# A two-layer decoder on one core: where GpSimd clears semaphores, and which engine adds the gate's bias

### What is the reference?

```
def _L1_ffn_ref(x, gate_w, gate_b, w1, b1, w3, b3, w2, b2, sw1, sb1, sw3, sb3, sw2, sb2):
    xf = x.reshape(-1, DIM)                         # 1792 x 256
    logits = xf @ gate_w + gate_b                   # 1792 x 16
    scores = softmax(logits, axis=-1)
    top_vals, top_idx = top_k(scores, 2)
    cw = (one_hot(top_idx, 16) * top_vals[..., None]).sum(axis=1)
    h = einsum('td,edh->teh', xf, w1) + b1
    g = einsum('td,edh->teh', xf, w3) + b3
    y = einsum('teh,ehd,te->td', silu(h) * g, w2, cw) + cw @ b2
    z = silu(xf @ sw1 + sb1) * (xf @ sw3 + sb3) @ sw2 + sb2
    return y + z
...
x = layernorm(x + L1_attn(x))
x = layernorm(x + L1_xattn(ctx, x))
x = layernorm(x + L1_ffn(x))
```

### What was edited?

The three early stages no longer share one scope. Constants and the first two attentions put their semaphores into a scope `opening`, which GpSimd clears in the third stage, behind its first memset (56 semaphores). The third stage puts its own into a scope `middle`, which GpSimd clears in the block of the expert tiles, where it has nothing else to do (63 semaphores). The block between the third stage and the routing is gone. The semaphore of the feed-forward's weights and a new one join the list that is cleared at the end of the program (62 in place of 60).

The gate's bias is loaded as 112 equal rows in place of one, the product with the ones is dropped, and VectorE adds the bias to all of `raw` (112 x 256 elements, one instruction) before the softmax.

```diff
+    def borrowed(self, stack, keep=False):
+        before = self.scope, self.in_scope
+        self.scope, self.in_scope = stack, []
+        yield self.in_scope
+        self.scope, self.in_scope = before
+        if not keep:
+            stack.close()
...
+    k.gate_b = k.sb(stack, "gate_b", [T, 1, E])
...
-                sp.dma_start(gate_b[:, :], d["L1_ffn_gate_b"].rearrange("(a n) -> a n", a=1)).then_inc(gate_loaded, 16)
+                sp.dma_start(k.gate_b[:, 0, :], d["L1_ffn_gate_b"].rearrange("(a n) -> a n", a=1).to_broadcast([T, E])).then_inc(gate_loaded, 16)
...
                 nc.gpsimd.memset(zeros, 0.0).then_inc(zeroed, 1)
+                for one in k.over:
+                    pool.sem_clear(one)
                 nc.gpsimd.iota(ramp, ...).then_inc(ramped, 1)
...
                         for c in range(C):
-                            nc.tensor.matmul(out, k.x_feat[:, c, b * T:(b + 1) * T], gate_w[:, c, :], start=(c == 0), stop=False)
-                        mm = nc.tensor.matmul(out, k.ones[0:1, 0:T], gate_b[:, :], start=False, stop=True)
+                            mm = nc.tensor.matmul(out, k.x_feat[:, c, b * T:(b + 1) * T], gate_w[:, c, :], start=(c == 0), stop=(c == C - 1))
...
                     raw = k.raw[:, :, :]
+                    nc.vector.tensor_tensor(raw, raw, k.gate_b[:, :, :].to_broadcast([T, NB, E]), ALU.add).then_inc(gate_biased, 1)
+                    dve.wait_ge(gate_biased, 1)
                     nc.vector.tensor_reduce(row[:, 0, :], raw, AX.X, ALU.max).then_inc(routed, 1)
...
+            @block.gpsimd
+            def _(pool):
+                for one in k.finished:
+                    pool.sem_clear(one)
...
-        with k.semaphores():
-            phase_constants(k)
+        with k.semaphores(), ExitStack() as middle:
             place_ffn_weights(k, stack)
-            phase_kernel_and_cluster_attention(k)
-            phase_feed_forward_and_both_attentions(k)
-        with k.semaphores():
+            with k.borrowed(ExitStack()) as opening:
+                phase_constants(k)
+                phase_kernel_and_cluster_attention(k)
+                with k.borrowed(middle, keep=True) as k.finished:
+                    k.over = opening
+                    phase_feed_forward_and_both_attentions(k)
             phase_experts(k)
```

More of the change, by code:

```diff
@@ L69, in semaphores @@
     @contextmanager
+    def borrowed(self, stack, keep=False):
[5 more added lines that the diff above has]
+            stack.close()
+    @contextmanager
     def semaphores(self):
         with ExitStack() as self.scope:
-            self.in_scope = []
+            self.in_scope = made = []
             yield
-            nc, made = self.nc, self.in_scope
+            nc = self.nc
             with nc.Block() as block:
@@ L871, in phase_feed_forward_and_both_attentions @@
         gate_w = k.sb(s, "e_gate_w", [P, C, E])
-        gate_b = k.sb(s, "e_gate_b", [1, E])
         e_unit, kept_by_act, order = ring_units()
@@ L1998, in phase_routing_and_shared_expert @@
         k.early_loaded = k.sem("r_early_loaded")
+        gate_biased = k.sem("r_gate_biased")
         exped, routed, picked = k.sem("r_exped"), k.sem("r_routed"), k.sem("r_picked")
```

### What did one profiled run look like?

The page is one execution under the profiler, slowest core; times in us unless marked ns, Lnnn a source line. Parts: engine busy times, 40 slices in busy tenths (PEclk is TensorE's granted clock), DMA queues, the critical chain, the costliest instruction groups (busy, mean ns, idle before and its releaser), DMA issues. The chain is left out here.

```text
span 1772.9 us, 22066 instructions
## 1 busy us (share of the span) xinstructions
PE 1591.4 (90%) x7720; PEld 965.3 (54%) x7720; DVE 797.5 (45%) x1831; ACT 704.1 (40%) x1385; POOL 111.6 (6%) x166
## 2 busy tenths in 40 slices
PE   6687699999999999998889999999988799899960
PEld 5565445565565555555455545555555455577750
DVE  3666734156339238345634334433334332244436
ACT  1444430137436534733744455545543111133320
POOL 1000000000100100100010000000000051000015
PEclk9998789999999999999989999999998799999985
DMA  9422202400000000010000000002000561354523
GB/s 279 159 70 70 70 19 90 163 0 1 1 1 0 1 0 1 11 56 9 27 10 10 10 18 9 18 10 59 1 1 1 186 223 42 117 153 145 154 81 108
DMA packets 57273, 105.61 MB, mean 60 GB/s; under 512 B 6027, under 2 KB 36190, under 8 KB 57167
## 3 DMA queue, kind: packets, MB, share of 16 engines
q1 hardware_dynamic: 54094, 96.87, 16.9%
q0 software_dynamic: 3072, 7.34, 1.4%
HBM read 87.28 MB, written 16.91 MB: 59 GB/s over the span
## 5 line engine op out<-in xcount | busy, mean ns | idle before, releaser
L988 PE MATMUL c_ring<-arena 128*128 128x448 f32 x1024 | 391.8, 541 | 3.4 <-DVE arena L1549 3.4
L988 PEld LDWEIGHTS c_ring<-arena 128*128 128x128 f32 x1024 | 192.1, 190 | 186.5 <-issue 178.6
L1811 DVE TENSOR_REDUCE arena<-d_sc_ps 112x2 f32<-112x974 f32 x64 | 75.0, 1172 | 199.8 <-PE d_sc_ps L1132 199.8
L1094 PE MATMUL c_ring<-arena 128*122 128x512 f32 x256 | 122.6, 606 | 5.0 <-ACT arena L1395 5.0
L1308 ACT ACTIVATE arena<-c_ring,ffn_scale 128x448 f32<-128x448 f32 x64 | 40.2, 633 | 205.1 <-PE c_ring L988 205.0
L1078 PE MATMUL c_ring<-arena 128*128 128x487 f32 x256 | 118.6, 592 | 1.6 <-ACT arena L1372 1.6
L974 PE MATMUL c_ring<-x_feat,arena 128*128 128x448 f32 x256 | 100.8, 553 | 0.7 <-PEq L365 0.7
L1442 ACT ACTIVATE arena<-d_sc_ps,arena 112x487 f32<-112x487 f32 x128 | 84.5, 670 | 3.5 <-DVE arena L1811 3.4
L1144 PEld LDWEIGHTS d_sc_ps<-ident,arena 112*122 112x122 f32 x512 | 52.5, 145 | 48.9 <-issue 48.9
L1132 PE MATMUL d_sc_ps<-arena 64*112 64x487 f32 x256 | 72.3, 643 | 7.0 <-ACT arena L1442 6.4
L974 PEld LDWEIGHTS c_ring<-x_feat,arena 128*128 128x128 f32 x256 | 49.5, 195 | 48.4 <-issue 47.1
(11 more groups left out here) (325 smaller groups left out, 2573.6 us busy)
## 6 DMA issues: line engine op xcount, KB each, us to landing
t_b<-in_ffn_b SPq DMA_DIRECT2D x43, 352.0 KB, 3.6
arena<-in_ffn_w SPq DMA_DIRECT2D x18, 704.0 KB, 8.3
arena<-in_ctx_tok SPq DMA_DIRECT2D x32, 375.0 KB
arena<-in_ctx_feat SPq DMA_DIRECT2D x16, 375.0 KB, 3.0
d_qk<-in_ctx_tok SPq DMA_DIRECT2D x16, 375.0 KB
sorted_x<-d_qk SPq DMA_DIRECT2D x11, 512.0 KB, 6.6
t_x<-sorted_x SPq DMA_DIRECT2D x43, 128.0 KB, 2.9
sorted_y<-t_ys SPq DMA_DIRECT2D x43, 128.0 KB, 2.9
```

The lines of the kernel that those rows point to most:

```text
L988: mm = nc.tensor.matmul(ring[:, at, 0:GN], weight[:, c, o * P:(o + 1) * P], src[:, c, :], start=(c == 0), stop=(c == HC - 1))
L1094: mm = nc.tensor.matmul(ring[0:JT, at, :], kvin[:, lane, c, j * JT:(j + 1) * JT], wkv[:, c, INNER:2 * INNER], start=(c == 0), stop=(c == C ...
L1811: nc.vector.tensor_reduce(mx[:, lane, 2 * p:2 * p + 2], sim_ps[0:T, :, 0:NJ], AX.X, ALU.max, negate=True).then_inc(e_maxed, 1)
```

### How long did it take before?

| | |
|---|---|
| median of three runs | 1784.6 us (1774.87 to 1784.92) |
| the profiled execution, its own time | 1774.71 us |
| its span in the profile | 1772.9 us |
| TensorE busy | 1591.4 us (90%), 7720 products |
| VectorE busy | 797.5 us (45%) |
| ScalarE busy | 704.1 us (40%) |
| GpSimd busy | 111.6 us (6%) |
| granted TensorE clock, mean | 0.95 of full |

### Faster or slower?

New time over old: 0.9885, so faster.

The changed kernel takes 1760.24 us (median of six runs, 1752.78 to 1765.15) where the kernel before takes 1784.66 us (1773.56 to 1785.76). The ratio is 0.9885, 95% interval 0.9853 to 0.9917: 20.5 us of 1784.66, and the interval allows 15 to 26. The two medians differ by 24.4 us; they come from six runs each, which scatter over 12 us, so the gain is taken from the ratio. The profiled execution took 1753.80 us, its span is 1752.1 us (before: 1774.71 and 1772.9).

A forecast was written before the change was run, and what follows sets the result against it. TensorE, busy 90% of the span, was taken to bound the touched stages. 1784.6 - 8.9 (pause) - 3.3 - 1.9 (bias products) + 0.15 (final list) = 1770.6; a little more from the clock gave 1770 us, range 1758 to 1777.

The forecast's parts named there:

- The pause is made of clears: Before the routing stage: about 8.9 us of TensorE's 9.90 us idle are semaphore clears, some 0.075 us each, all on the path.
- The moved clears cost nothing: 56 clears at the feed-forward's start, some 4.2 us, and 63 beside the expert tiles, 4.7 us, were to delay nothing.
- The two clears more at the program's end: At the program's end: the final clear list grows from 60 to 62, adding 0.15 us.
- The bias products at full clock: First three gate groups: dropping bias products of 0.30 us a batch, four batches a group, saves 3.3 of 3.6 us.
- the last group at the low clock: Last gate group: dropping bias products of 0.48 us a batch saves 1.9 us, bare on the path.
- the 0.3 us held back: First three gate groups: only 3.3 of 3.6 us was counted, as they stand in a TensorE-bound stage.
- The clock, "a little more": TensorE's granted clock: fewer small products may hold it up, taking the sum from 1770.6 to 1770 us.
- The opposite case: Granted clock falls to 0.94 in attentions (1000 to 1370 us) and shared expert, adding 15.7 and 4.8 us, ending at 1791.
- The restart stays slow: Shared expert's start: TensorE restarts at about half clock after the pause, and this was expected to stay so.
- The addition on VectorE hides: Before the softmax: the added 0.42 us VectorE sum hides behind the shared expert's first products, needed until about 1398.

### Why was the prediction right in direction and range, and too small in size?

The main cause of the measured gain is two things of nearly equal weight, both on TensorE's path. The 120 semaphore clears by GpSimd stood alone between two stages: moving them cut TensorE's idle time there from 9.90 to 0.56 us, 9.3 us, and with the clears moved alone the kernel took 9.6 us less (ratio 0.9946, interval 0.9929 to 0.9964). Taking the gate's bias products off TensorE shortened the four gate groups by 6.7 us and kept the granted clock from falling behind the first of them, 1.6 us more; a further 1.4 us of clock, behind the second group, is in the traces but not shown to come from either edit. With the bias moved alone the kernel took 8.4 us less (ratio 0.9953, interval 0.9932 to 0.9974). Together 19.0 of the 20.8 us between the two profiled spans lie between the first gate group and the shared expert.

**The forecast.** It was 1770 us, 1758 to 1777, a gain of 14.6 us. The time is 1760.24 us, inside the range near its lower end, and the gain by the ratio is 20.5 us. "Within 1%" had been held likelier (0.64) than "faster by over 1%" (0.33); the ratio of 0.9885 is the latter, though its interval reaches to 0.9917. The place and the sign of each large term held; the sum was some 6 us short. The traces show 4.5 of these 6: the clock 2.4 us, the bias products in the first three groups 1.1 and in the last 0.4, the pause 0.4, and 0.15 that it had taken off for two more clears at the end. The other 1.5 us lie within the interval of the gain.

**The pause is made of clears: right.** The forecast took 8.9 us for the clears, 0.075 us each. TensorE's idle time of 9.90 us less the 0.69 us that it took for an ordinary change of stage gives 9.2, so its sum was already 0.3 us short here; 9.3 came. With a block of its own and one clear, TensorE idled 0.89 us; with 63 clears 5.85 us; with 120, 9.90 us. That is (9.90 - 0.89) / 119 = 0.076 us a clear, and an extra block with one clear costs 0.33 us, without it about 0.25 (an estimate). The ordinary change of stage had been put at 0.69 us, it is 0.56.

**The moved clears cost nothing: right.** In the third stage GpSimd spends 3.44 us on 56 clears (4.2 had been forecast) ahead of the ramp, a row of numbers that it makes for VectorE:

```profile
232.15 0.95 POOL L950 MEMSET d_qk<- 128x1024 f32 x1 [94.85 <-POOLq L377]
236.54 0.23 POOL L953 IOTA d_work<- 128x112 f32 x1 [3.44 <-issue]
```

The ramp is ready at 236.77 and the first VectorE instruction behind the wait for it starts at 264.7. Beside the expert tiles GpSimd had no other work. From the first product of the expert tiles to the end the three kernels that clear semaphores beside the tiles take 244.6 to 244.8 us, and the three that do not 243.2 to 245.1 us, so no cost is seen there either. With the clears moved alone the kernel took 9.6 us less, no less than the 9.3 us of the pause. The two clears more at the program's end, 0.15 us in the forecast, are in no row of the profile, and no run shows what they cost.

**The bias products at full clock, 3.3 us of the 3.6 us: too small.** Each of the first three groups, which run at full clock, became 1.47 us shorter, 4.4 us in all. The forecast priced a bias product by the distance from its own start to the next start, 0.30 us. But a batch (four gate products and two bias products in the trace) went from 0.79 us (0.49 from the first gate product to the bias, then 0.30) to 1.59 / 4 = 0.40 us: the gate products, too, start closer together once nothing stands between them. The same held in the last group at the low clock, where 1.9 us was forecast and 5.44 - 3.17 = 2.27 us came. The right price was the whole batch less its bare gate products. Nothing was hidden by the other engines, either: the 0.3 us held back for that was wrong as well. From the end of the second group to the products behind the 1.91 us pause it is 22.61 us before and 22.62 us now, so the 1.47 us of that group came through whole. In the group without the bias, products of 16 columns follow one another every 1.59 / 16 = 0.099 us. The Trainium skill, page "TensorE: Matmul & The Clock Gate", section "Back-to-back issue gap", says that in a stream of weight loads and products the distance from one product to the next is set by both, and gives about 81 ns for products of 128 columns. The trace agrees as far as it goes: products of only 16 columns are still 0.099 us apart here, and a bias product, with its single row, takes 0.30 / 2 = 0.15 us and so is no cheaper.

**The clock, "a little more": the step that failed by most.** It had been allowed some 0.6 us. The stretches from the first and the second group to the next transposes of `x_tok` became 3.11 and 2.84 us shorter, and 1.47 us of each is product time: 3.11 + 2.84 - 2 x 1.47 = 3.0 us of clock. Behind the first group the granted clock was 0.83 over 10 us in both kernels that had the bias products, and 1.00 over the same stretch in the changed kernel and in that with the bias moved alone, with TensorE busy the whole 10 us in all four. What TensorE did before the fall was a run of 24 products of 16 columns over 3.06 us and four of 487 columns over 1.0 us; with 16 in place of the 24, over 1.59 us, no fall came. So at this place the fall, and with it 1.64 us, is shown to hang on the bias products. But such a run does not always bring a fall: behind the second group, with the same 24 products in 3.06 us, the kernel before kept a granted clock of 1.00 for 20 us. What else it takes was not found.

The 1.37 us behind the second group are not shown to come from the bias. There the clock fell only 22 us later, at a pause of 1.91 us: over 25 us it was 0.80 with the bias products, with and without the clears moved, and 0.86 in the changed kernel, but 1.00 with the bias moved alone, whose TensorE code in that stretch is that of the changed kernel. So a part of it follows neither edit. The opposite case that the forecast had named, a clock that falls to 0.94 and ends at 1791 us, did not come: the mean over the span rose from 0.950 to 0.958.

**The restart stays slow: right.** The first four products of the shared expert take 3.33 us after a pause of 9.90 us and after one of 0.56 us alike. The next four took 2.72 us before and take 1.99 us now:

```profile
1395.78 2.72 PE L2072 MATMUL f_up_ps<-x_feat,arena 128*128 128x448 f32 x4
...
1373.99 1.99 PE L2085 MATMUL f_up_ps<-x_feat,arena 128*128 128x448 f32 x4
```

From the first to the ninth product it is 5.68 us before and 5.87 with the bias moved alone, both behind 9.90 us of pause, and 4.94 now and 5.22 with the clears moved alone, both behind 0.56. So the long pause cost some 0.5 to 0.9 us more at the low clock.

**The addition on VectorE hides: right.** It takes 0.42 us and starts together with the first product; no product waits for it. From the start of the shared experts to their last product TensorE is idle for 0.55 us (132.23 less 131.68), before for 0.57 us (133.04 less 132.47).

**What is not from the change.** From the span's start to the first gate group the changed kernel's profile is 2.75 us shorter, from the shared expert to the end 1.0 us longer (381.2 against 380.2 us). The code up to the third stage is the same, and that stretch differs by 8 us among kernels with the same instructions there; behind the start of the shared experts the six traces scatter from 380.2 to 382.6 us. So no part of either is put down to the change.

### What carries over to other kernels?

Look at what stands between two stages: engines that are all idle while one does bookkeeping lose that time whole, and a row of semaphore clears is such a thing at 0.076 us each here, while a block with a single clear costs 0.33 us. Put it beside work of another engine in a stage where its own engine is free and nothing early depends on it. A product that only adds a bias should be priced as the group with it less the group without it, not as its own start-to-start distance, and one should look at the granted clock behind a run of narrow products: here half again as many products cost another 1.6 us of clock behind one group, and none right behind another.

### What did the runs show that was not expected?

- A clear costs 3.44 / 56 = 0.061 us in the third stage's block beside running engines, and 0.076 us in a block of its own, where the other engines wait. Why was not tried.
- A run of 24 narrow products, with TensorE busy all the time by the profile, was followed by a granted clock of 0.83 over 10 us at the first gate group (two traces) and by 1.00 for 20 us at the second. No run of 16 was followed by such a fall (four traces).
- In the second gate group's wake the clock falls at the same pause of 1.91 us in five kernels and not in the one with the bias moved alone; why is open.
- The first two attentions, whose instructions are the same in all six kernels, took 231.1 to 239.1 us up to the third stage, and from there to the first gate group 943.9 to 949.4 us. In the slowest of these openings the mean granted clock was 0.87, in the fastest 0.90:

```profile
0.00:239.06 239.06, 173.77 (x752) 132.56 (x753) 139.81 (x425) 91.78 (x212) 11.84 (x25) 0.87 0.38 120
```

This is the kernel with one clear in a block; the next is that with the clears moved alone:

```profile
0.00:231.20 231.20, 165.69 (x753) 126.54 (x753) 139.75 (x425) 91.72 (x212) 11.84 (x25) 0.90 0.39 124
```

The two differ by 8 us, where the times of one kernel scatter over 12 us in six runs. This is why the traces were compared stretch by stretch here; whether it is the whole cause of that scatter was not settled.
